# A transformer layer on one core: the waits at both ends of the attention, and the steps in which its output is turned

## The chip, the cores and the metric

The kernel runs on one core of a Trainium2 chip. A core has five engines that run side by side, each through its own list of instructions in order: TensorE (PE, matmuls; its weight loads are listed as PEld), VectorE (DVE), ScalarE (ACT), GpSimd (POOL) and SyncE (SP, which here only issues transfers). They wait for each other through semaphores. The metric is device time in microseconds, the median of several runs. A profile is one execution seen by the hardware profiler.

## What is computed

The reference is one pre-norm layer over 4 sequences of 1024 tokens with 256 features, in float32:

```python
x = x + attention(layernorm(x), q_w, k_w, v_w, o_w)  # 16 heads of 16, causal, ALiBi slopes
x = x + ffn(layernorm(x), ...)
# ffn: every token goes to one of 8 experts
eid = argmax(x @ centroids.T)
alpha = sigmoid(sum(x * centroids[eid]))
xln = layernorm(x) * ln_g[eid] + ln_b[eid]
out = x + alpha * (relu(xln @ w1[eid] + b1[eid]) @ w2[eid] + b2[eid])
```

## The kernel before, in words

The work runs in three stages. **The start**: eight chunks of 512 tokens (`CH` = 8) are normalised, turned (transposed on PE) and multiplied by the query, key and value weights. Queries and keys are split into three bfloat16 parts and put aside in memory; the score chunks of attention group 0 are already computed between chunks 4 to 7. The first multiplication (`chunk`, line 1961) waits for the turned input, one half copied by DVE (line 1317) and the other by ACT (line 946), and for all three weights at once (`weights_in`). ACT's first instruction of all is that copy.

**The attention**: 16 groups (`NG` = 16; 4 heads of one sequence each), each in 12 steps (`NS`). In step s of group n PE computes transposed scores (`exp_scores`, line 1705), ACT takes their exponentials (line 1024), POOL zeroes what lies above the diagonal (`select_causal`, line 826, in steps 0 to 3 and 8 to 11), and PE multiplies the result of two steps ago with the values (`values`, line 1724). In the same step PE computes four chunks of the plain scores of group n+1 (`score_chunk`, line 1684), of which DVE takes row maxima (`maximum`, lines 1242 and 1245): these are the maxima that group n+1 subtracts. Per step PE's order is: exp scores of the first two heads, chunks 0 and 1, exp scores of the other two, chunk 2, values, chunk 3, and then whatever else the step has.

The chunks and all smaller jobs of PE share three banks of PSUM in turn (`RING`), in the order that `ring_jobs` writes out by hand; a job waits (`ring_free`) until the job three places earlier has been read out by its reader.

A group's output is finished for query half 0 with step 3's values and for half 1 with step 11's. ACT copies it out (`copy_o`), PE turns it with four transposes (`turn_output`, job "out", line 1604), ACT copies the result (`copy_turned`, line 969) one step later, DVE takes the reciprocals of the row sums (`sum_reciprocals`, line 1250), and POOL scales (`attention_out`, line 818). Half 0 is turned in step 8 of its own group and half 1 in step 4 of the next.

In between, from group 4 on, the first six chunks of tokens pass through the output projection, the second normalisation and the choice of an expert, each over four groups: even groups carry the turning of the attention (steps 7 and 9), a projection and the ranks of another chunk; odd groups a projection, `turn_y` (steps 8 and 9), the affinities (`affinity`, step 10, line 1775, copied by `copy_afft`) and on POOL the packing of token rows (`pack`, lines 521 and 523, one piece a step in steps 8 to 11). At a group's end POOL runs `maxima_parts` (lines 747 to 755) for the group after, whose result PE turns at the end of step 0 (`turn_maxima`, line 1694).

**Behind the groups** the last two chunks go through the same path without cover, expert by expert lists are counted, and the packed rows are stored to memory (`store_packed`, line 1102) and gathered again. Three first tiles (`turn_first`, `up_first`, `turn_inner_first`, `down_first`; lines 2010 and 2027) of tokens known early are worked on between the small jobs. POOL gathers their rows (`gather_first`, line 835). The expert weights, 2 MB an expert, are loaded by SP at that time. Then 36 tiles of 128 tokens run through their experts (lines 2091 and 2101).

Of the kernel before, what the change touches and what calls it, by code (L numbers as in the profile page):

```python
# [83 lines left out]
OUT_TURN = (8, 4)  # L84
# [14 lines left out]
def ring_jobs():  # L99

    yield "maxima", 0, 0
    for n in range(NG):
        one, two, three, four = (chunk_in(n, stage) for stage in range(4))
        is_last = n == NG - 1
        for s in range(NS):
            if not is_last:
                for h in range(HG):
                    yield "chunk", n + 1, (s, h)
            if s == 0:
                yield "maxima", n, 1  # L110
            if s == 1 and two is not None:
                yield "proj", two, 1
            if s == OUT_TURN[1] and n > 0:
                yield "out", n - 1, 1
            if s == 5 and four is not None:
                yield "list", four, 0
            if s == 5 and three is not None:
                yield "rank", three, 0
            if s == 6 and not is_last:
                yield "maxima", n + 1, 0  # L120
            if s in (7, 9) and one is not None:
                yield "at", one, s // 8
            if s == OUT_TURN[0]:
                yield "out", n, 0
            if s in (8, 9) and two is not None:
                yield "yt", two, s - 8
            if s == 10 and two is not None:
                yield "affT", two, 0
            if s == 10 and is_last:
                yield "at", CH - 2, 0  # L130
            if s == 11:
                if one is not None:
                    yield "proj", one, 0
                if two is not None:
                    yield "aff", two, 0
                if is_last:
                    yield "at", CH - 2, 1
            if is_last and s in FIRST_JOBS:
                yield FIRST_JOBS[s], 0, 0
    yield "proj", CH - 2, 0  # L140
    yield "proj", CH - 2, 1
    yield "rank", CH - 3, 0
    yield "out", NG - 1, 1
# [56 lines left out]
OUT_AT = (OUT_TURN[0] + 1, OUT_TURN[1] + 1)  # L200
# [3 lines left out]
def layer_kernel(nc, x, wq, wk, wv, wo, cent, ln_g, ln_b, w1, b1, w2, b2,  # L204
# [9 lines left out]
    with ctx:  # L214
# [134 lines left out]
        weights_in = sem("weights_in")  # L349
# [227 lines left out]
        def _(sp):  # L577
# [8 lines left out]
            for i, w in enumerate((wq, wk, wv)):  # L586
                sp.dma_start(wqkv[:, i], w.rearrange("(c p) n -> p c n", p=P)).then_inc(weights_in, 16)
# [122 lines left out]
        def _(pool):  # L710
# [129 lines left out]
            def group(n, u):  # L840
# [3 lines left out]
                for s in range(NS):  # L844
# [4 lines left out]
                    if s == 10:  # L849
                        attention_out(n, 0)  # L850
# [22 lines left out]
                    if is_last and s in (9, 10):  # L873
                        gather_first(s - 9)
# [65 lines left out]
        def _(act):  # L940
# [55 lines left out]
            def group(n, u):  # L996
                one, two, three = (chunk_in(n, stage) for stage in range(3))
                for s in range(NS):
# [17 lines left out]
                    if s == OUT_AT[1] and n > 0:  # L1016
                        copy_turned(n - 1, 1)
                    if s == OUT_AT[0]:
# [52 lines left out]

            copy_xt(1, 0)
# [64 lines left out]
            copy_o(NG - 1, 1)  # L1137
            copy_rank(CH - 3)
            copy_turned(NG - 1, 1)
# [66 lines left out]
        def _(dve):  # L1206
# [174 lines left out]
            def group(n, u):  # L1381
                two, three, four = (chunk_in(n, stage) for stage in range(1, 4))
                for s in range(NS):
# [4 lines left out]
                    def between(h):  # L1388

                        for out, at in (((n - 1, 1), OUT_AT[1]), ((n, 0), OUT_AT[0])):  # L1390
                            if s == at and out[0] >= 0 and h == 2:
# [93 lines left out]
            residual(CH - 2, 0)  # L1485
            residual(CH - 2, 1)
            sum_reciprocals(NG - 1, 1)
# [114 lines left out]
        def _(pe):  # L1602
# [28 lines left out]
            pe.wait_ge(weights_in, 16 * 3)  # L1631
# [232 lines left out]
            def group(n, u):  # L1864
# [4 lines left out]
                for s in range(NS):  # L1869
# [25 lines left out]
                    if s == OUT_TURN[1] and n > 0:  # L1895
# [9 lines left out]
                    if s == OUT_TURN[0]:  # L1905
# [17 lines left out]
            def chunk(k, b, f):  # L1923
# [15 lines left out]
                def project_v(w):  # L1939
                    after(pe, v_sb, 2 * k + w - 1)  # L1940
# [14 lines left out]
                for i in range(4):  # L1955
                    m = (i % 2) * P
                    after(pe, resid_s, 4 * k + i - 3)
# [26 lines left out]
            values(NG - 1, 0, NS - 2)  # L1984
            project(CH - 2, 0)
            values(NG - 1, 0, NS - 1)
# [54 lines left out]
            turn_output(NG - 1, 1)  # L2041
# [18 lines left out]
            fill_list(CH - 3)  # L2060
            rank(CH - 1)
            count_rows()
            down_first(0, 0)
# [112 lines left out]
```

## Time and profile before

| | |
|---|---|
| median of 3 runs | 947.86 us (946.99 to 948.75) |
| the profiled execution | 950.27 us, of which its span on the core 948.5 us |
| PE busy | 908.2 us (96%) |
| DVE busy | 637.9 us (67%) |
| ACT busy | 532.4 us (56%) |
| POOL busy | 447.3 us (47%) |

The span is from the first to the last instruction on the core; what lies around it belongs to the execution but not to any engine. Busy time is the sum over an engine's instructions; the ends of matmuls are modelled, so a busy PE can contain short waits. The start runs to about 112 us, the groups to about 628 us, the tiles from about 683 us.

### The profile page before, as it was taken

The page shows a single profiled execution, that of the slowest core. Times are in us where ns is not written, and L with a number is a line of the kernel's source. Part 1 is how long each engine was busy: PE and PEld are TensorE (multiplying, and loading weights), DVE is VectorE, ACT ScalarE, POOL GpSimd, SP SyncE. Part 2 cuts the span into 40 slices and gives each one's busy share as a digit, 9 for nine tenths or more (in the row PEclk, how much of TensorE's full clock was granted, in tenths as well). Part 3 has the DMA queues.
Part 4 walks back from the last instruction along what each step waited for, and adds up shares of the span by engine and source line. Part 5 has one row for each costly group of instructions (what it writes and reads, how often), then busy time and mean ns, then how long its engine had stood idle before and what let it go on. Part 6 is the DMA issues. An engine that isn't in the chain of part 4 may idle for free.

```text
span 948.5 us, 19173 instructions
## 1 busy us (share of the span) xinstructions
PE 908.2 (96%) x6079; PEld 544.1 (57%) x6080; DVE 637.9 (67%) x2066; ACT 532.4 (56%) x912; POOL 447.3 (47%) x757
## 2 busy tenths in 40 slices
PE   8999999999999999999999999988999999999998
PEld 4655533333343444433433443455699999999997
DVE  4578788889888888888788888437544344434443
ACT  3554567667666666667567567645543444344342
POOL 4544422332257576667676685756322232232221
PEclk9999999999999999999999999999999999999999
DMA  7887556533652663455446423799211111111100
GB/s 241 193 244 145 150 67 70 69 38 37 87 70 41 97 69 60 78 69 78 80 50 97 82 29 73 252 337 284 91 48 51 40 53 52 49 41 51 45 23 4
DMA packets 68031, 88.57 MB, mean 93 GB/s; under 512 B 9916, under 2 KB 52271, under 8 KB 67763
## 3 DMA queue, kind: packets, MB, share of 16 engines
q1 hardware_dynamic: 60852, 71.36, 38.9%
q0 software_dynamic: 4992, 12.61, 4.5%
q10 hardware_dynamic: 2112, 3.68, 1.4%
q8 instruction: 38, 0.62, 0.3%
q14 instruction: 37, 0.30, 0.1%
HBM read 63.88 MB, written 26.10 MB: 95 GB/s over the span
## 4 chain that ended last, share of the span: by engine, by line
PE 80%; DVE 12%; POOL 2%; issue 2%; DMA 2%; ACT 1%; POOLq 0%; ACTq 0%; DVEq 0%
PE ps L2091 14%; PE ps L2101 13%; PE ps L1684 13%; PE ps L1724 13%; PE ps L1705 10%; DVE ps L1242 6%; PE ps L1961 5%; PE ps L1604 4%; PE ps L1755 2%; PE ps L1948 2%; DVE mx L1245 2%; DMA packed_tokens<-arena 2%; PE ps L2027 1%; DVE st L1339 1%; DVE arena L1227 1%
## 5 line engine op out<-in xcount | busy, mean ns | idle before, releaser
L1024 ACT ACTIVATE arena<-ps 128x1024 f32<-128x1024 f32 (+3 forms) x384 | 295.7, 813 | 113.3 <-PE ps L1705 111.5
L1242 DVE CUSTOM_DVE_ANT_0 ps<-ps,mask_home 128x512 f32<-128x512 f32 (+3 forms) x512 | 240.8, 513 | 39.2 <-PE ps L1684 36.9
L1684 PE MATMUL ps<-arena 99*128 99x512 bf16 (+3 forms) x768 | 229.1, 330 | 17.9 <-DVE mx L1242 10.4
L1684 PEld LDWEIGHTS ps<-arena 99*128 99x128 bf16 x768 | 73.0, 96 | 206.0 <-DVE mx L1242 84.7
L1705 PE MATMUL ps<-arena 102*128 102x512 bf16 (+3 forms) x768 | 188.1, 326 | 0.1
L1245 DVE TENSOR_REDUCE mx<-ps 128x1 f32<-128x512 f32 x256 | 165.6, 686 | 31.6 <-PE ps L1684 29.6
L1724 PE MATMUL ps<-arena 128*32 128x512 f32 (+3 forms) x1536 | 163.6, 498 | 0.0
L826 POOL TENSOR_SCALAR_AFFINE_SELECT arena<-arena 128x512 f32<-128x512 f32 x128 | 81.4, 636 | 151.0 <-ACT arena L1024 150.0
L2091 PEld LDWEIGHTS ps<-arena 128*128 128x128 f32 x1152 | 134.3, 192 | 1.9
L2091 PE MATMUL ps<-arena 128*128 128x128 f32 x1152 | 134.4, 275 | 0.0
L2101 PE MATMUL ps<-arena 128*128 x576 | 130.3, 379 | 0.0
L1176 ACT ACTIVATE arena<-ps,tabT 128x128 f32<-128x128 f32 x144 | 41.0, 368 | 149.0 <-PE ps L2091 149.0
L908 POOL DMA_INDIRECT arena<-packed_tokens,ids x36 | 37.5, 1041 | 171.2 <-DVE arena L1583 157.3
L2101 PEld LDWEIGHTS ps<-arena 128*128 128x128 f32 x576 | 106.6, 190 | 13.1
L1563 DVE TENSOR_SCALAR arena<-ps,tabT 128x128 f32<-128x128 f32 x144 | 40.6, 344 | 94.4 <-PE ps L2091 94.3
L1705 PEld LDWEIGHTS ps<-arena 102*128 102x128 bf16 x768 | 68.5, 98 | 33.7 <-ACT arena L1024 4.4
L1242 DVE DVE_READ_ACCUMULATOR2_ANT mx<- 128x1 f32 x512 | 71.9, 140 | 0.0
L1184 ACT COPY arena<-arena 128x2048 f32 x36 | 68.3, 1900 | 4.2 <-DMA packed_tokens<-arena 2.2
L1604 PE MATMUL ps<-identF,arena 128*128 128x128 f32 x417 | 63.8, 275 | 6.5 <-POOL arena L818 3.2
L1961 PE MATMUL ps<-arena 128*128 128x512 f32 x128 | 62.5, 610 | 2.0 <-ACT arena L946 2.0
L1724 PEld LDWEIGHTS ps<-arena 128*32 128x32 f32 x1536 | 30.2, 108 | 57.3 <-issue 40.2
L1604 PEld LDWEIGHTS ps<-identF,arena 128*128 128x128 f32 x417 | 49.2, 141 | 17.2 <-POOL arena L818 3.7
(216 smaller groups left out, 937.9 us busy)
## 6 DMA issues: line engine op xcount, KB each, us to landing
arena<-qk_parts SPq DMA_DIRECT2D x192, 128.0 KB
arena<-in_L_ffn_w_dram SPq DMA_DIRECT2D x16, 1024.0 KB, 11.8
qk_parts<-arena SPq DMA_DIRECT2D x32, 384.0 KB, 3.7
arena<-in_L_attn_x_dram SPq DMA_DIRECT2D x14, 512.0 KB, 5.0
packed_tokens<-arena SPq DMA_DIRECT2D x5, 1026.0 KB, 8.9
packed_tokens<-arena ACTq DMA_DIRECT2D x3, 1026.0 KB, 6.5
arena<-mrows SPq DMA_DIRECT2D x96, 4.0 KB, 1.7
b2r<-in_L_ffn_b_dram SPq DMA_DIRECT2D x1, 1024.0 KB
```

The source lines that it names most:

```text
L826: pool.affine_select(out=block_cols, in_=block_cols, pattern=[[0, HG], [1, P]], compare_op=ALU.is_ge, fill=0.0, base=0, channel_multiplier ...
L1024: act.activation(probs[s % 3][:, 2 * p:2 * p + 2, c:], ps[:, 2 * p:2 * p + 2, c:], ACT.Exp).then_inc(exp_s, 1)
L1184: act.copy(first[:, u], w_cols[:, bass.ds(e * EACH, DC * F)]).then_inc(first_s, 1)
L1242: dve.tensor_tensor_reduce(src, src, maskF[:, HALF - w:], 1.0, LOW, ALU.add, ALU.max, dst).then_inc(max_s, 1)
L1245: dve.tensor_reduce(dst, src, AX, ALU.max).then_inc(max_s, 1)
L1604: return pe.transpose(dst, src, identF[0:rows, 0:rows])
L1684: pe.matmul(ps[:, score_bank(n, s, h), 0:chunk_cols(s)], q_aug[u][0:KS, t // 4, h, (t % 4) * P:(t % 4 + 1) * P], k_aug[u][0:KS, h, c * HAL ...
L1705: mm = pe.matmul(ps[:, h, c:], k_aug[u][0:KE, h, kt * P:(kt + 1) * P], q_aug[u][0:KE, half, h, c:], start=True, stop=not (s in DIAG and st ...
L1724: mm = pe.matmul(ps[32 * h:32 * h + 32, 6, c:], v_grp[u][:, kt, h, :], probs[s % 3][:, h, c:], start=(kt == 0), stop=(s in (3, NS - 1)))
L1961: mm = pe.matmul(ps[:, 2 + i, :], wqkv[:, i // 2, c, m:m + P], xnT[:, f, c], start=(c == 0), stop=(c == DC - 1))
L2091: mm = pe.matmul(ps[:, 1 + b // 4, b % 4 * P:(b % 4 + 1) * P], first[:, u, c * F + b * P:c * F + (b + 1) * P], eT[:, u, c], start=(c == 0) ...
L2101: mm = pe.matmul(ps[:, 5 + u, 0:D], hT[:, b], w_cols[:, bass.ds(e * EACH + (DC * F + b * D), D)], start=(b == 0), stop=(b == FC - 1))
```

## The change

**At the start** each of the three weights has a semaphore of its own and is waited for just ahead of its first use; ACT gets a one-column copy as its first instruction, behind POOL's first memset.

**In the groups** half 0 of the output is turned in step 10 in place of 8 (in the last group still in step 8), half 1 in step 3 of the next group in place of 4. ACT's copy and DVE's reciprocals follow one step behind, in steps 11 and 4. POOL scales half 0 in step 11 in place of 10 (in the last group still in step 10) and half 1 in step 6 as before. In step 11 this puts `attention_out` behind `select_causal` and ahead of the last piece of `pack`.

**In the last group** POOL gathers the first two of the early tiles in steps 10 and 11, not in 9 and 10.

**Behind the groups** PE runs the last values ahead of the projection of chunk 6, turns the last output between the two halves of that projection and not behind `turn_first(0)`, and ACT's copy, DVE's reciprocals and the ring's order follow. The first half of `down_first(0)` is put ahead of the rank of the last chunk and of the row count.

```diff
 RING = (7, 4, 5)
-OUT_TURN = (8, 4)
+def out_turn(n, half):
+    if half:
+        return 3
+    return 8 if n == NG - 1 else 10
...
                 yield "proj", two, 1
-            if s == OUT_TURN[1] and n > 0:
+            if s == out_turn(n - 1, 1) and n > 0:
                 yield "out", n - 1, 1
...
                 yield "at", one, s // 8
-            if s == OUT_TURN[0]:
+            if s == out_turn(n, 0):
                 yield "out", n, 0
...
     yield "proj", CH - 2, 0
+    yield "out", NG - 1, 1
     yield "proj", CH - 2, 1
     yield "rank", CH - 3, 0
-    yield "out", NG - 1, 1
     yield "at", CH - 1, 0
...
-OUT_AT = (OUT_TURN[0] + 1, OUT_TURN[1] + 1)
 DIAG = [s for s in range(NS) if on_diagonal(s)]
...
-        weights_in = sem("weights_in")
+        weights_in = [sem(f"weights_in{i}") for i in range(3)]
         ident_in, tabs_in = sem("ident_in"), sem("tabs_in")
...
             for i, w in enumerate((wq, wk, wv)):
-                sp.dma_start(wqkv[:, i], w.rearrange("(c p) n -> p c n", p=P)).then_inc(weights_in, 16)
+                sp.dma_start(wqkv[:, i], w.rearrange("(c p) n -> p c n", p=P)).then_inc(weights_in[i], 16)
             load_x(0, 1)
...
                         attention_out(n - 1, 1)
-                    if s == 10:
+                    if s == out_turn(n, 0) + (2 if is_last else 1):
                         attention_out(n, 0)
...
                             pack(pool, two, (s - 6,))
-                    if is_last and s in (9, 10):
-                        gather_first(s - 9)
+                    if is_last and s in (10, 11):
+                        gather_first(s - 10)
                     if three is not None:
...
                         copy_at(CH - 2, 0)
-                    if s == OUT_AT[1] and n > 0:
+                    if s == out_turn(n - 1, 1) + 1 and n > 0:
                         copy_turned(n - 1, 1)
-                    if s == OUT_AT[0]:
+                    if s == out_turn(n, 0) + 1:
                         copy_turned(n, 0)
...
+            act.wait_ge(ones_s, 1)
+            act.copy(affT[:, 0:1], onesB[:, 0:1])
             copy_xt(1, 0)
...
             copy_o(NG - 1, 1)
+            copy_turned(NG - 1, 1)
             copy_rank(CH - 3)
-            copy_turned(NG - 1, 1)
             act.wait_ge(first_table_s, 1)
...
-                        for out, at in (((n - 1, 1), OUT_AT[1]), ((n, 0), OUT_AT[0])):
-                            if s == at and out[0] >= 0 and h == 2:
+                        for out in ((n - 1, 1), (n, 0)):
+                            if s == out_turn(*out) + 1 and out[0] >= 0 and h == 2:
                                 sum_reciprocals(*out)
...
             residual(CH - 2, 0)
+            sum_reciprocals(NG - 1, 1)
             residual(CH - 2, 1)
-            sum_reciprocals(NG - 1, 1)
             row_stats(CH - 2)
...
             pe.wait_ge(xt_half_sb, 1)
-            pe.wait_ge(weights_in, 16 * 3)
...
                         project(two, 1)
-                    if s == OUT_TURN[1] and n > 0:
+                    if s == out_turn(n - 1, 1) and n > 0:
                         turn_output(n - 1, 1)
...
                         turn_attention(one, s // 8)
-                    if s == OUT_TURN[0]:
+                    if s == out_turn(n, 0):
                         turn_output(n, 0)
...
                 def project_v(w):
+                    if k == w == 0:
+                        pe.wait_ge(weights_in[2], 16)
                     after(pe, v_sb, 2 * k + w - 1)
...
                     m = (i % 2) * P
+                    if k == 0:
+                        pe.wait_ge(weights_in[i // 2], 16)
                     after(pe, resid_s, 4 * k + i - 3)
...
             values(NG - 1, 0, NS - 2)
+            values(NG - 1, 0, NS - 1)
             project(CH - 2, 0)
-            values(NG - 1, 0, NS - 1)
+            turn_output(NG - 1, 1)
             project(CH - 2, 1)
...
             turn_first(0)
-            turn_output(NG - 1, 1)
             turn_attention(CH - 1, 0)
...
             fill_list(CH - 3)
+            down_first(0, 0)
             rank(CH - 1)
             count_rows()
-            down_first(0, 0)
             down_first(0, 1)
             fill_list(CH - 2)
```

## Rows read from the trace of the kernel before

**Rows 1.** the page, part 4: chain that ended last, by engine

```profile
PE 80%; DVE 12%; POOL 2%; issue 2%; DMA 2%; ACT 1%; POOLq 0%; ACTq 0%; DVEq 0%
```

**Rows 2.** instructions at the start: start us, us, engine, line, work [idle before]

```profile
8.14 1.28 ACT L946 ACT_TABLE_LOAD   x1 [8.00 <-PE ps L1604]
8.20 0.69 DVE L1317 COPY arena<-ps 128x512 f32<-128x512 f32 x1 [0.53 <-PE ps L1604]
...
9.44 0.58 ACT L946 COPY arena<-ps 128x512 f32<-128x512 f32 x1
...
10.17 8.80 PE L1961 MATMUL ps<-arena 128*128 128x512 f32 x16 [2.00 <-ACT arena L946]
...
23.14 7.03 PE L1961 MATMUL ps<-arena 128*128 128x512 f32 x16
```

**Rows 3.** stretches: length, engines busy (x instructions), PEclk, DMA share, GB/s

```profile
12.00:14.00 2.00, 2.00 (x4) 0.87 (x3) 0.67 (x3) 0.60 (x1) 1.21 (x2) 0.50 0.86 287
...
656.00:658.00 2.00, 2.00 (x7) 1.53 (x6) 1.96 (x7) 1.48 (x4) 1.76 (x2) 0.52 0.75 258
```

**Rows 4.** waits of PE from 118 to 600 us: total us, times, longest

```profile
PE ps L1684 <- ACT turned L969: 2.1, 5, 0.4
```

**Rows 5.** instructions of group 1, steps 9 to 11

```profile
164.52 1.89 DVE L1245 TENSOR_REDUCE mx<-ps 128x1 f32<-128x512 f32 x3 [0.29 <-PE ps L1684]
...
166.32 0.24 DVE L1250 RECIPROCAL rec<-turned 128x16 f32<-128x16 f32 x1
...
169.84 0.23 PE L1684 MATMUL ps<-arena 99*128 99x128 bf16 x1 [0.36 <-DVE mx L1245]
```

**Rows 6.** chain of work in group 1: start us, us, what

```profile
163.50 0.44 PE ps L1604 x4
```

**Rows 7.** instructions from step 9 of group 7 to step 1 of group 8

```profile
356.99 0.39 PE L1684 MATMUL ps<-arena 99*128 99x512 bf16 x1 [0.42 <-ACT turned L969]
...
361.97 0.62 POOL L818 TENSOR_TENSOR arena<-turned,rec 128x256 f32<-128x256 f32 x1
...
363.00 0.72 ACT L1024 ACTIVATE arena<-ps 128x256 f32<-128x256 f32 x2
...
363.80 0.64 POOL L826 TENSOR_SCALAR_AFFINE_SELECT arena<-arena 128x512 f32<-128x512 f32 x1
...
364.42 1.22 POOL L523 TENSOR_SCALAR arena<-arena,small 128x256 f32<-128x256 f32 x1
...
367.05 0.24 PE L1694 MATMUL ps<-identB,mparts 128*48 128x128 bf16 x1 [0.15 <-POOL mparts L755]
...
367.93 0.43 DVE L1242 CUSTOM_DVE_ANT_0 ps<-ps,mask_home 128x256 f32<-128x256 f32 x1
```

**Rows 8.** instructions from step 10 of group 15 on

```profile
622.92 1.09 ACT L1024 ACTIVATE arena<-ps 128x512 f32<-128x512 f32 x2
...
623.51 1.34 POOL L835 DMA_INDIRECT gat<-packed_tokens,ids  x1 [0.31 <-issue]
...
626.15 0.65 PE L1604 MATMUL ps<-identF,arena 128*128 128x128 f32 x4 [1.77 <-POOL arena L818]
...
637.56 3.72 PE L1755 MATMUL ps<-wo_home,arena 128*128 128x256 f32 x16 [0.73 <-ACT arena L975]
...
652.83 0.19 DVE L1356 TENSOR_REDUCE arena<-affs 128x4 f32<-128x32 f32 x1 [1.66 <-DMA packed_tokens<-arena]
...
654.68 0.19 PE L1790 MATMUL ps<-cumB,onesB 128*128 128x32 bf16 x1 [2.38 <-DVE cumB L536]
...
655.62 5.40 PE L2027 MATMUL ps<-arena 128*128 x16 [0.56 <-issue]
...
662.78 0.58 ACT L1125 COPY arena<-ps 128x512 f32<-128x512 f32 x1 [3.37 <-PE ps L2010]
...
667.99 3.72 PE L2027 MATMUL ps<-arena 128*128 x16 [0.55 <-ACT arena L1131]
```

**Rows 9.** chain of work behind the groups

```profile
636.93 15.80 DMA packed_tokens<-arena
```

## Prediction

> **What bounds the kernel now.** I read the page first: its chain of work that ended last lies on PE for 80% and on DVE for 12% [rows 1]. So time is won only where PE waits, or where DVE does in the stretches in which DVE leads. Then I read, for each of the three places of the change, the instructions in order of time with the idle time ahead of them, and beside them the chain and the waits.
>
> At the start the reader is to see one gap: PE's first multiplication begins at 10.17 us after 2.00 idle, released by ACT's copy at line 946 [rows 2]. That copy ran at 9.44 because a table load of 1.28 us stood ahead of it from 8.14; DVE's copy of the other half had ended at 8.20 + 0.69 = 8.89. The 16 multiplications then took 8.80 us, where the same 16 of the next chunk took 7.03 [rows 2]; the granted clock was 0.50 from 12 to 14 us, the 1.2 GHz level [rows 3].
>
> In the groups two patterns matter. In the early ones DVE leads from step 9 on: PE's third chunk of step 11 waits 0.36 us for a maximum [rows 5]. In the odd ones (5, 7, 9, 11, 13) PE waits 0.42 us in step 9 for `copy_turned`; it stands in ACT's list behind a copy of `turn_y` [rows 7]. The waits of the whole stretch show that this comes 5 times, 2.1 us in all [rows 4].
>
> Behind the groups PE waits four times for work that is in the wrong place in somebody's list [rows 8]: 1.77 us for POOL's scaling at 626.15, 0.73 for ACT's copy at 637.56, and 2.38 for the counts at 654.68, which hang on the 15.80 us store of packed rows [rows 9]: DVE idled 1.66 us for it at 652.83.
>
> **The start, worked out.** The early one-column copy takes the table load out of the path. ACT's copy then begins where the load began, at 8.14, and ends near 8.72; DVE's ends at 8.89 and is last. PE began 0.15 us behind the copy's end (10.17 less 9.44 and 0.58), so it begins at 9.04: gain 1.1 us. Splitting the weights' semaphore I cost at nothing: no idle time of PE here ends with a weight. Whether the granted clock falls again is the open price. It fell after PE had idled 2.00 us, from 8.17 on; with the change PE still idles about 0.9 there, to 9.04. If the clock stays at 2.4 GHz, 8.80 becomes 7.03, another 1.8 us at most; if a load becomes late instead, the 1.1 is lost. I take 1.1, bounds 0 and 2.9.
>
> **The groups, worked out.** One `turn_output` is 0.44 us of PE [rows 6], wherever it stands, so a move gains only where PE would have waited.
>
> *Early groups (0 to 3).* In step 9 DVE idles 0.29 us, held up by the transposes of step 8, and then spends 0.24 on the reciprocals [rows 5]. Both leave the stretch in which DVE leads; the transposes go to the end of step 10, where PE waits for DVE anyway. But the ring shifts: now the second chunk of step 11, not the third, waits for the last maximum of step 10, and PE has some 0.17 us of work behind it that was ahead of it. Gain 0.29 + 0.24 - 0.17 = 0.36 a group, 1.4 us for four. *Even groups (4 to 14)* have the transposes of `turn_attention` in steps 7 and 9 and less idle time of this kind; between nothing and 0.36 I take 0.2, six times: 1.2 us. In the last group the transposes of half 1 come in step 3, ahead of exponentials that ACT waits for: a loss of up to 0.44, which I take whole. Even and early groups together: -2.2 us.
>
> *Odd groups.* The wait of 0.42 [rows 7] goes, but `copy_turned` of step 11 again stands behind a copy that waits for PE (`copy_afft`), and PE's second chunk of step 11 waits for it: I estimate 0.3, so 0.1 is left. Then POOL. Before, its list ran 0.62 (scaling) in step 10, a piece of packing, `select_causal` at 363.80 (0.64), a piece of 1.22, and then the five small operations of `maxima_parts`, which ended at 367.05 (1.4 us after 364.42 + 1.22); PE's `turn_maxima` already waited 0.15 for them. With the scaling moved behind `select_causal` of step 11, that one cannot begin earlier to make room: it needs the exponentials that end at 363.00 + 0.72 = 363.72, and these I put at about 363.65, since what PE gains from the lost wait ACT spends on `copy_turned` ahead of them. So 363.65 + 0.64 + 0.62 + 1.22 + 1.4 = 367.55, about 0.5 us later than before. PE is late with the first chunk of step 1 by as much, and DVE, which had no idle time ahead of 367.93, is late with it; it has about 0.1 of slack up to step 3. Loss 0.45 in each of five groups: +2.2 us. Bounds: nothing, if POOL's list is quicker than I think, and the whole of what is behind `select_causal`, 0.62 + 1.22 = 1.84 a group.
>
> In odd groups the transposes of step 3 come ahead of a chunk that waits for DVE, and the ring holds them up until the same maximum: I take nothing for it. The groups together: -2.2 + 2.2 = 0.
>
> **Behind the groups, worked out.** *Gather.* POOL's gather took 1.34 us from 623.51, ahead of `select_causal` of step 10, whose exponentials had ended at 622.92 + 1.09 = 624.01 [rows 8]. With it one step later, the select and the scaling behind it begin 0.7 earlier (624.85 to 624.1), and so does PE at 626.15. *Order of the last output.* Its chain leaves PE's and ACT's path, but ACT still runs a rank copy, an exponential, a register load, two scalings and two copies in a row behind the projection, which itself ends 0.44 later; of the 0.73 I count 0.3. So the store starts 1.0 earlier. *The store.* If it keeps its 15.80 us, it lands 1.0 earlier; I take that, with nothing as the lower bound, and 1.66 more as the upper [rows 8].
>
> *The first half of `down_first(0)`.* Eight of the 16 matmul rows of 655.62 go into the wait of 2.38. Before, the 16 took 5.40 us at a granted clock of 0.52 [rows 3], after the wait and 0.56 more of idling; the same 16 of tile 1 took 3.72 [rows 8]. Moved, half of them (1.86) are hidden, and with the gap filled I expect the clock not to fall (5.40 - 3.72 = 1.68). That is 3.5; the next to be late is ACT, which had idled 3.37 for PE at 662.78, so I take 3.3. Bounds: 1.9 and 3.5. Together 4.3 us, bounds 1.9 and 6.2.
>
> **The sum.** -1.1 + 0 - 4.3 = -5.4 us: the profiled execution, 950.27 us with 1.8 around its span, would become 944.9. It lies 2.4 above the median of the runs shown, 947.86, from which I forecast 942.5.
>
> **Rivals.** (1) POOL is not late: select or packing slides into idle time, and the 2.2 us of the odd groups are not lost: 940.3. For it speaks that POOL is idle for half of the span; against it that its list was back to back here. (2) The clock falls on the split `down_first` too: 1.4 to 1.7 of the gain is gone, 944.1. For it speaks that the rows around it are still broken by short waits. (3) The slow stretch at the start is gone: 1.8 more, 940.7. Against it: PE still idles before it, if less. The Trainium skill ("TensorE: Matmul & The Clock Gate", "Part 1: The HAM clock gate") has the half clock as the default, and activity as what releases it; by that rule the slow stretch is only moved, and the fall at 0.52 behind a gap agrees. (4) The store lands well before it is needed and DVE is bound by the affinities instead: 1.66 more, 940.8. Against it stands the 15.80 us. The skill ("DMA: Bandwidth & Descriptors", "Queues, rings and completion order") has each DMA engine alternate between queues packet by packet, by which ACT's lone store beside SP's weights would not take that long; the trace does not agree. (5) The other side: PE waits in every odd group for the full 1.84 us behind `select_causal`, and DVE hands it on: 5 x 1.84 = 9.2, less 2.2 of the other groups and 5.4 of the ends: 949.5. It is slower than before once the wait exceeds 1.5 us a group. (6) Nothing: the start's gain is swallowed by the landing of the next input, and the end's by the lists that wait for the store: 947.9.
>
> **Chances and range.** Forecast 0.50, (1) 0.17, (2) 0.10, (3) 0.08, (4) 0.05, (5) 0.04, (6) 0.06. Runs of this kernel spread by about 0.2%, 1.9 us; what is nearer than that can't be told from no change. Faster by more: the forecast and rivals 1 to 4, 0.90; same 0.06; slower 0.04. For 8 in 10 the range takes in rivals 1 to 4 and, for the unknown prices of the store and the clock, 1.3 us below and 1.7 above them: 939.0 to 945.8.
>
> **What would show it.** Right: the table load begins before 3 us and the first row of line 1961 near 9.0; the 0.42 waits on `copy_turned` in step 9 are gone and smaller ones stand in step 11; `turn_maxima` behind odd groups waits 0.6 to 0.8 us for line 755; early groups are some 0.4 us shorter; line 2027 begins ahead of the count's wait and its 16 rows take 3.7 us in all; the tiles begin about 5 us earlier. Wrong: no longer wait at line 1694 (rival 1), a granted clock near 0.5 at 655 us (rival 2) or none at 12 us (rival 3). What would overturn the forecast is a new wait that comes in every group: 0.4 us in each of 15 is more than all the ends give.

## The result and the profile after

The changed kernel takes 947.15 us (median of 19 runs, 945.47 to 949.18) where the kernel before takes 948.53 on the same chip (19 runs). The ratio is 0.9982, with a 95% interval of 0.9974 to 0.9989: 1.0 to 2.5 us faster. Forecast were 5.4 us, and the time lies above the range. The profiled execution has a span of 946.2 us, 2.3 less than before. All lines behind the edits have moved by 5 to 11: 1604 is now 1611, 1694 is 1700, 1961 is 1971, 2010 is 2021, 2027 is 2038, 2091 is 2101.

The end of the chain is where a reader sees first that something new is in the way. By engine, the page's part 4 (ACT had 1% [rows 1]):

```profile
PE 78%; DVE 12%; ACT 3%; issue 2%; POOL 2%; DMA 2%; ACTq 0%; SPq 0%; POOLq 0%; DVEq 0%
```

**The start.** Instructions of the changed kernel, in order of time; they answer to [rows 2]:

```profile
0.82 1.28 ACT L1078 ACT_TABLE_LOAD   x1 [0.67 <-PEq L2175]
...
8.04 0.58 ACT L951 COPY arena<-ps 128x512 f32<-128x512 f32 x1 [5.74 <-PE ps L1611]
...
8.83 7.13 PE L1971 MATMUL ps<-arena 128*128 128x512 f32 x16 [0.78 <-DVE arena L1324]
...
21.13 7.13 PE L1971 MATMUL ps<-arena 128*128 128x512 f32 x16 [0.83 <-ACT arena L955]
```

The table load is out of the path, the first row came 1.34 us earlier, and the 16 took 7.13 us, not 8.80. The second chunk then waits 0.83 for ACT, so 2.0 us are won. In the stretch of [rows 3] the granted clock is 1.00:

```profile
12.00:14.00 2.00, 2.00 (x6) 0.89 (x5) 0.87 (x3) 0.60 (x1) 1.04 (x1) 1.00 1.03 353
```

**The groups.** Waits of PE from 80 to 620 us (total us, times, longest); the last answers to [rows 4], the second is new, and the first is longer than before:

```profile
PE ps L1700 <- POOL mparts L760: 3.9, 5, 0.8
PE ps L1611 <- DVE mx L1249: 3.4, 5, 0.7
PE ps L1690 <- ACT turned L974: 2.0, 5, 0.4
```

The first of them in the kernel before, in the same stretch:

```profile
PE ps L1694 <- POOL mparts L755: 1.0, 5, 0.2
```

Step 3 of group 7, and step 11 of it to step 1 of group 8 (beside [rows 7]):

```profile
338.20 0.63 PE L1611 MATMUL ps<-identF,arena 128*128 128x128 f32 x4 [0.68 <-DVE mx L1249]
...
339.58 0.57 DVE L1249 CUSTOM_DVE_ANT_0 ps<-ps,mask_home 128x384 f32<-128x384 f32 x1 [0.79 <-PE ps L1690]
...
361.15 0.64 POOL L831 TENSOR_SCALAR_AFFINE_SELECT arena<-arena 128x512 f32<-128x512 f32 x1 [1.49 <-ACT arena L1029]
361.75 0.62 POOL L823 TENSOR_TENSOR arena<-turned,rec 128x256 f32<-128x256 f32 x1
362.36 1.21 POOL L528 TENSOR_SCALAR arena<-arena,small 128x256 f32<-128x256 f32 x1
363.55 0.26 POOL L752 TENSOR_SCALAR nm<-mx 128x16 f32<-128x16 f32 x1
...
364.98 0.24 PE L1700 MATMUL ps<-identB,mparts 128*48 128x128 bf16 x1 [0.74 <-POOL mparts L760]
```

POOL runs selection, scaling, packing and maxima back to back, as forecast, and PE waits 0.74 instead of 0.15. Step 3 shows what was not forecast: the turn is held up by the maximum that frees its bank, the next exponent and plain scores stand behind it on PE, and then DVE itself runs dry for 0.79 us.

**Behind the groups.** The same kernel's instructions from group 15 on, beside [rows 8]:

```profile
625.25 0.66 PE L1611 MATMUL ps<-identF,arena 128*128 128x128 f32 x4 [0.98 <-POOL arena L823]
...
635.66 3.72 PE L1761 MATMUL ps<-wo_home,arena 128*128 128x256 f32 x16 [1.60 <-ACT arena L980]
...
649.27 0.17 DVE L1363 TENSOR_REDUCE arena<-affs 128x4 f32<-128x32 f32 x1
...
650.64 1.99 PE L2038 MATMUL ps<-arena 128*128 x8 [0.16 <-ACT arena L1138]
652.77 1.99 PE L2038 MATMUL ps<-arena 128*128 x8
...
657.09 0.56 ACT L1132 COPY arena<-ps 128x512 f32<-128x512 f32 x1
...
668.75 3.69 PE L2021 MATMUL ps<-arena,eT_first 128*128 x8 [0.42 <-issue]
...
670.26 3.70 ACT L1191 COPY arena<-arena 128x2048 f32 x2 [5.37 <-DMA packed_tokens<-arena]
673.86 0.58 ACT L1132 COPY arena<-ps 128x512 f32<-128x512 f32 x1
...
674.50 2.03 PE L1611 MATMUL ps<-identF,arena 128*128 128x128 f32 x10 [2.05 <-ACT arena L1132]
676.68 4.52 PE L2038 MATMUL ps<-arena 128*128 x16 [0.15 <-ACT arena L1138]
681.04 3.73 PE L2101 MATMUL ps<-arena 128*128 128x128 f32 x32
```

Up to ACT's copy at 657.09 all goes as forecast or better: it came at 662.78 before, 5.7 us later. The tiles, however, begin only 2.3 us earlier. The part of the kernel before that answers to the second half, not among the rows shown above:

```profile
665.37 0.37 ACTq L1102 DMA_DIRECT2D packed_tokens<-arena  x1
...
672.54 3.70 ACT L1184 COPY arena<-arena 128x2048 f32 x2 [2.23 <-DMA packed_tokens<-arena]
...
674.18 3.70 PE L2010 MATMUL ps<-arena,eT_first 128*128 x8 [0.41 <-issue]
...
683.30 3.73 PE L2091 MATMUL ps<-arena 128*128 128x128 f32 x32
```

From the third first tile (line 2010, now 2021) to the first late tile it was 9.1 us; now it is 12.3. The chain of the changed kernel has the reason:

```profile
659.66 9.72 DMA packed_tokens<-arena
```

The last store was issued 5.7 us earlier, but ACT's copies of expert weights (line 1191), which wait for it, began only 2.3 us earlier, and ACT's copy of PE's result stands behind them in its list. PE runs dry for 2.05 us, and while the rows at 676.68 run the clock is at the 1.2 GHz level for a time:

```profile
676.00:678.00 2.00, 1.85 (x6) 1.27 (x5) 1.51 (x6) 0.72 (x4) 0.65 (x1) 0.50 0.37 135
```

**Three marks.** To compare profiles I use three rows of PE: A, the first `turn_maxima` of all, in chunk 6 (88.99 before); B, that of step 0 of the last group (601.29); C, the first late tile (683.30). Behind C both kernels take 265.2 us. The marks of a row are those of one execution; the ratio is that of the medians, against the kernel before in the same series of runs.

| profile of | A | A to B | B to C | ratio to before (95%) |
|---|---|---|---|---|
| before | 88.99 | 512.30 | 82.01 | |
| changed | 87.08 | 513.43 | 80.53 | 0.9982 (0.9974 to 0.9989) |
| start alone | 87.16 | 512.29 | 81.19 | 0.9992 (0.9980 to 1.0005) |
| turns alone | 88.81 | 513.47 | 83.66 | 1.0020 (1.0010 to 1.0030) |
| turns back | 87.75 | 512.29 | 82.17 | 0.9986 (0.9975 to 0.9997) |
| scaling behind maxima | 87.54 | 510.66 | 83.37 | 0.9966 (0.9952 to 0.9980) |
| half 1 in step 4 | 88.22 | 511.49 | 80.76 | 0.9968 (0.9956 to 0.9980) |
| ACT's order | 87.88 | 513.47 | 78.79 | 0.9974 (0.9960 to 0.9988) |
| down projection back | 87.37 | 513.44 | 80.47 | 0.9992 (0.9977 to 1.0007) |
| last weights late | 88.67 | 513.47 | 83.10 | 1.0015 (1.0002 to 1.0027) |
| stores apart | 88.61 | 513.46 | 83.58 | 1.0013 (1.0000 to 1.0026) |
| half a store | 88.57 | 513.49 | 77.69 | 0.9967 (0.9954 to 0.9979) |
| three edits | 87.50 | 508.66 | 78.37 | 0.9915 (0.9897 to 0.9933) |
| three edits, end back | 88.11 | 508.58 | 81.56 | 0.9945 (0.9924 to 0.9966) |

The groups repeat to 0.06 us where their code is the same. The two ends do not: with the changed start A lies between 87.08 and 88.67, and with the changed end as it stands B to C lies between 80.0 and 83.4, 81.4 on average (five profiles: changed, turns back, scaling behind maxima, half 1 in step 4, and the last of the three under "The clock at the start"). With the end of the kernel before it lies between 81.2 and 83.7, 82.0 on average (five profiles too: before, start alone, turns alone, and the first two of those three, 81.47 and 81.81). So a difference of 1 to 2 us behind B between two single profiles shows little by itself.

### The profile page after: what moved, and what is told of

It is laid out like the page before. It is cut to its first block, busy times and chain, and to the rows that moved or that the text cites. A ratio compares the mean times of both kernels' runs of the same rounds, so it can differ in the third digit from the quotient of the medians.

```text
span 946.2 us, 19174 instructions
## 1 busy us (share of the span) xinstructions
PE 907.3 (96%) x6079; PEld 543.9 (57%) x6080; DVE 638.2 (67%) x2066; ACT 531.3 (56%) x913; POOL 447.2 (47%) x757
## 2 busy tenths in 40 slices
DMA packets 68030, 88.57 MB, mean 94 GB/s; under 512 B 9915, under 2 KB 52270, under 8 KB 67762
## 4 chain that ended last, share of the span: by engine, by line
PE 78%; DVE 12%; ACT 3%; issue 2%; POOL 2%; DMA 2%; ACTq 0%; SPq 0%; POOLq 0%; DVEq 0%
PE ps L2101 14%; PE ps L2111 13%; PE ps L1730 13%; PE ps L1690 12%; PE ps L1711 10%; DVE ps L1249 6%; PE ps L1611 4%; PE ps L1971 4%; PE ps L1761 3%; PE ps L1956 2%; DVE mx L1252 2%; DMA packed_tokens<-arena 1%; ACT arena L1029 1%; DVE arena L1234 1%; DVE mx L1249 1%
## 5 line engine op out<-in xcount | busy, mean ns | idle before, releaser
L831 POOL TENSOR_SCALAR_AFFINE_SELECT arena<-arena 128x512 f32<-128x512 f32 x128 | 81.4, 636 | 165.1 <-ACT arena L1029 164.1
## 6 DMA issues: line engine op xcount, KB each, us to landing
packed_tokens<-arena ACTq DMA_DIRECT2D x3, 1026.0 KB, 11.7
```

Of the source, the lines that this page charges most:

```text
L831: pool.affine_select(out=block_cols, in_=block_cols, pattern=[[0, HG], [1, P]], compare_op=ALU.is_ge, fill=0.0, base=0, channel_multiplier ...
```

## The experiments

**The change in parts.** First the start alone, and the turns alone, on the kernel before (edits as in the diff above).

> The kernel before with the start's two edits alone (the early one-column copy on ACT and a semaphore for each weight). Theory: PE's first projection begins near 8.9 us, takes 7.1 us at the 2.4 GHz level, the second chunk begins about 2 us earlier than 23.14, and these 2 us reach the end undiminished: 0.998 of the kernel before. Rival: the last store of packed rows lands when the DMA engines have worked off what stands before it, and the end gives half or more of it back: 0.999 or more.

Measured 0.9992 and a profile that is 1.83 us earlier at A, takes the same 512.29 through the groups, and 81.19 behind them. The 2 us exist in this profile, but the ratio allows at most 1.9 us, with 0.8 in the middle: the rival's number is nearer. Its mechanism is not shown, for the end gives nothing back in this profile (81.19 against 82.01).

> The kernel before with the moved turns alone (half 0 in step 10, half 1 in step 3, POOL's scaling of half 0 behind the selection of step 11). Theory, from the two traces: 11 early and even groups gain 0.27 us each, five odd groups lose 0.8 each, the last one 0.4: the last group begins about 1.1 us later than before, and the time rises by 1 to 1.5 us (1.001 to 1.0015). Rival, the prediction's account: gains and losses of the groups cancel, within 0.3 us.

Measured 1.0020: the turns make the kernel slower. From A to B it takes 1.17 us more than before. The prediction's zero for the groups is out.

> The changed kernel with the turns in steps 8 and 4 and POOL's scaling in step 10 again, start and end as changed. Theory: the last group begins about 1.1 us earlier than in the changed kernel, and what lies behind the groups is as there: 0.997 of the kernel before. Rival: the end is tied to the landing of the last store and swallows it: 0.998, like the changed kernel.

Measured 0.9986. The groups take 512.29, 1.14 less than in the changed kernel, but the time doesn't fall: behind B it took 82.17, with 6.63 us on the third down projection. Beside "start alone", timed on the same chip, this kernel has only the end's edits more: 948.79 against 948.86 us. As the lists stand, the edits behind the groups are worth nothing that can be measured, within some 1.6 us either way by the two intervals.

**The odd groups.**

```diff
-                    if s == out_turn(n, 0) + (2 if is_last else 1):
+                    if is_last and s == 10:
                         attention_out(n, 0)
...
                 if not is_last:
                     maxima_parts(n + 1, 1)
+                    attention_out(n, 0)
```

> The changed kernel with one edit: POOL's scaling of half 0 stands behind the five maxima operations at the end of a group, not ahead of them. Theory: those operations come 0.62 us earlier, line 1700 behind an odd group waits about 0.2 us as before the change, not 0.74 to 0.80, and five odd groups give back 0.45 to 0.5 each: the time falls by 2.3 us against the changed kernel (about 0.9957 of the kernel before). Rival: PE is held at that place by DVE's maxima anyway, and the wait only changes its name: less than 0.5 us.

The wait at line 1700 (here 1701) fell from 3.9 us to what it was before the change:

```profile
PE ps L1701 <- POOL mparts L760: 1.0, 5, 0.2
```

From A to B it is 2.77 us less than the changed kernel, a little over the 2.3 expected. The time fell less, 0.9966 against 0.9982: this profile has its last store issued 2.2 us earlier, and yet ACT's copies of weights begin at 670.30, where they began in the changed kernel.

```profile
657.46 11.97 DMA packed_tokens<-arena
```

The next edit is one line, `return 4` for half 1 where the change has 3.

> The changed kernel with one edit: half 1 is turned in step 4 again, half 0 stays in step 10. Theory: in odd groups the turn of step 3 was held up by the maximum that frees its bank, and behind it stood the next exponent scores; without it the 0.25 to 0.34 us that an odd group loses in steps 0 to 6 are gone, six times, 1.5 to 2 us in all, and the last group has its 0.4 us back: 1.9 to 2.4 us less than the changed kernel. Rival: the turn costs its 0.44 us wherever it stands, and what is won at step 3 is lost at step 4: the same time within 0.5 us, and the odd groups' loss lies in the step 10 alone.

From A to B 1.94 us less: the turn in step 3 costs what the theory says, and the rival falls.

**The end.** The first down projection is put back behind the counts:

```diff
-            down_first(0, 0)
             rank(CH - 1)
             count_rows()
+            down_first(0, 0)
             down_first(0, 1)
```

> The changed kernel with the first down projection whole again behind the counts, the rest of the end as changed. Theory: PE idles there for 1 to 2 us, the granted clock falls to 0.50 on the 16 rows as in the kernel before, the third group of first-tile work starts 3 us later, but the last store is issued later by less and the tiles begin within 1.5 us of the changed kernel's 681.0: the same time to 1.5 us more. Rival, the prediction's account: all of the 3.3 us is lost again, 950.5 where the changed kernel has 947.2.

The instructions of this kernel:

```profile
653.25 5.40 PE L2038 MATMUL ps<-arena 128*128 x16 [0.55 <-issue]
...
671.80 3.70 PE L2021 MATMUL ps<-arena,eT_first 128*128 x8 [0.40 <-issue]
...
681.28 3.73 PE L2101 MATMUL ps<-arena 128*128 128x128 f32 x32
```

The 5.40 us are back, the third first tile comes 3.05 us later than in the changed kernel, and the late tiles 0.24; 0.30 of both was there at B already. So the move wins 2.75 us at the third first tile, and none of it arrives at the late ones. The store shows the same: it is issued at 663.00, 3.3 us later than in the changed kernel, but takes 7.53 us and not 9.72, and so lands only 1.2 later. The ratio, 0.9992, agrees with "the same to 1.5 us more" and not with the prediction's 3.3.

The 5.40 us themselves do not come in every execution. With the same order of this work, the 16 rows took 3.71 us in start alone and 3.72 and 3.71 in the two profiles of the kernel before with half of the start's edits, behind 0.51 to 0.61 us of idling; there the clock had been at 0.50 for a time from 625 to 627 us on instead. In turns alone they took 6.59.

Next, ACT's list:

```diff
             lay_first(0, 0)
-            lay_first(1, 1)
             copy_first(2, 0)
             rectify_first(2, 0)
+            lay_first(1, 1)
```

> The changed kernel with one edit behind the groups: on ACT the copy of expert weights for the second tile stands behind the copy and the rectifying of the third first tile, not ahead of them. Theory: what the end gained up to 657 us was handed back because these two stood behind 3.7 us of copies that waited for the last store; with one copy fewer ahead of them the third down projection starts 1.5 to 2.2 us earlier than 676.68 and the time falls by as much. Rival: the gather of the first tile, issued at 670.30 behind the same store, is what PE waits for, and the gain is below 0.5 us.

```profile
670.46 3.69 PE L2021 MATMUL ps<-arena,eT_first 128*128 x8 [0.48 <-issue]
676.59 3.72 PE L2038 MATMUL ps<-arena 128*128 x16 [0.32 <-ACT arena L1138]
680.14 3.73 PE L2101 MATMUL ps<-arena 128*128 128x128 f32 x32
```

From the third first tile to the late ones 9.7 us, not 12.3. Behind B it is 78.79, 1.7 less, of which 0.8 is the clock, which does not fall on these rows (3.72 us, not 4.52); with ACT's list unchanged it held once too, in the last profile under "The clock at the start" (3.71). What belongs to the order alone is the time from the start of the weight copies to the third down projection: 4.6 us here and 4.7 with the three edits below, and 6.3 to 6.8 in the five profiles with the changed end as it stands. The ratio, 0.9974, is lower than the changed kernel's but its interval overlaps.

Is it the weights that slow the last store? The last expert's two loads are put behind it:

```diff
             sp.wait_ge(ot_ready, 2 * NG)
+            for f in range(2):
+                sp.wait_ge(pk_out[f], 16 * CH // 2)
             load_weights(7)
```

> The changed kernel with one edit behind the groups: the two loads of the last expert's weights (2 MB) are issued when the last two stores of packed rows have landed. Theory: the store issued at 659.66 took 9.72 us because the weights kept all DMA engines busy to about 664 us; without them it lands in 4 to 6 us, the ACT copies start before 666 us, the third down projection starts about 3 us earlier, and the time falls by 2.5 to 3.8 us. Rival: the order of ACT's list and PE's own first tiles set that start, and the time falls by less than 1 us; or the late weights are missed by the last tiles and it rises.

A miss, and slower, 1.0015. The chain has both reasons: the store took 9.02 us without those weights beside it, and they then ran into the gather of the first late tile, 6.86 us where the changed kernel's median is 3.6:

```profile
661.24 9.02 DMA packed_tokens<-arena
...
671.17 6.86 DMA arena<-packed_tokens,ids
```

So the weights' last 2 MB are not what holds the store. The changed kernel's own trace agrees: from 661 to 664 us ACT's queue, the stores, takes 98.7% of the DMA engines' time, and SP's, which carries the weights, 7.6%. The other candidate is the store ahead of it, issued 4.67 us earlier on the same queue. ACT waits for its landing:

```diff
                 act.wait_ge(score_s, j + 1)
+                if j == CH - 1:
+                    act.wait_ge(pk_out[0], 16 * CH // 2)
                 act.dma_start(pk_rows[j], ...)
```

> The changed kernel with one wait more: ACT issues the last store of packed rows only when the last but one has landed. Theory: the last store took 9.72 us because it ran into the one issued 4.67 us ahead of it on the same queue; apart, the first lands in 8 to 9 us and the second in the 6.5 us that it took in the kernel before, so the tiles begin no later than 681.0, and the time is within 1 us of the changed kernel's. Rival: each store is slow by itself, because of the weights beside it; then both waits add up, the last lands past 673 and the time rises by 3 to 6 us.

The first store took 9.06 us alone, the second 7.4; the first weight copy began at 673.90, the time rose to 1.0013. Both waits add up, as the rival has it: starting the second early was not wasted. The rival's reason, the weights, is not shown, since the last store took 9.02 us without them. What a shorter first store gives:

```diff
-                act.dma_start(pk_rows[j], pks[:, j % 2]).then_inc(pk_out[j % 2], 16)
+                rows = 2 if j == CH - 2 else TC
+                act.dma_start(pk_rows[j][:, 0:rows], pks[:, j % 2, 0:rows]).then_inc(pk_out[j % 2], 16)
```

Not shown here: SP fills the two row blocks left out with those of an earlier chunk, ahead of that chunk's own store.

> The changed kernel with half of the last but one store of packed rows left out behind the groups (two of its four row blocks get older rows, written at some 585 us, so that part of the output is not the reference's). Theory: the last store lands late because it stands behind the one 4.67 us ahead of it; with 0.5 MB less to write it lands 2.5 us earlier, near 667, ACT's copies of weights follow, and the tiles begin 2 to 2.5 us earlier than 681.0. Rival: the last store takes its 9 to 10 us whatever stands ahead of it, and nothing moves by more than 0.5 us.

```profile
661.18 7.81 DMA packed_tokens<-arena
```

The last store took 7.81, not 9.72, and 9.8 us lie between the third first tile and the late ones; behind B it is 77.69, 2.84 less than the changed kernel and below everything else measured. Of that, 1.9 are the store: issued as long after B in both, it lets ACT's copies of weights start 1.9 us earlier. Another 0.8 is the clock, which held on the third down projection (3.72, not 4.52). The theory holds, as far as one profile tells: from the first store's issue to the last one's landing it is 12.5 us here, and 14.4 to 14.8 in four of the five profiles with the changed end as it stands, 16.7 in the fifth.

**The clock at the start.** Three kernels, one execution each: the early copy alone on the kernel before, the weights' semaphores alone on the kernel before, and the changed kernel with the weights waited for together.

> The kernel before with the early one-column copy on ACT alone, the weights waited for together. Theory: PE's idle time ahead of the first projection shrinks from 2.00 to 0.8 us and that alone keeps the granted clock at 1.00: its first row begins near 8.9 us and takes 7.13. Rival: the three weights are not there at 8.9 us; PE then waits for the third and the row begins later, with the clock down again.

> The kernel before with a semaphore for each weight alone, without the early copy on ACT. Theory as above: PE still idles 2.00 us and begins near 10.17, but the 16 rows take 7.0 to 7.2. Rival, the idle time decides: 8.8 as in the kernel before.

> The changed kernel with the three weights waited for together at the start, as in the kernel before. Theory: the split is what keeps the granted clock up, as the single look at the early copy alone suggests: the first projection begins near 8.8 us and takes 8.6 to 8.8, with the clock at 0.50 somewhere from 9 to 14 us. Rival: that look was chance and the shorter idle time is enough: 7.13.

The early copy alone, and then the semaphores alone:

```profile
8.80 8.83 PE L1963 MATMUL ps<-arena 128*128 128x512 f32 x16 [0.78 <-DVE arena L1319]
```

```profile
10.12 7.11 PE L1964 MATMUL ps<-arena 128*128 128x512 f32 x16 [1.96 <-issue]
```

In the third the rows took 7.13. So the slow stretch came with 0.78 us of idling ahead of it and stayed away with 1.96; with the early copy in, it came without the split once and stayed away without it once. Neither theory holds. Over all profiles of this case it came in three (before, turns alone, the early copy alone), stayed away in the other two that lack one of the edits, and stayed away in all 12 that have both. What decides it stays open.

**All together.** Half 1 in step 4, the scaling behind the maxima, and ACT's order; and then the same with the end's edits undone.

> The changed kernel with half 1 in step 4, POOL's scaling behind the maxima operations and the changed order of ACT's list together. By the profiles of the three alone the groups become 4 to 4.5 us shorter and the end 1.7: if all of it reaches the end, 0.992 to 0.993 of the kernel before. Rival: the last store lands near 669 us however early it is issued, as it did in the kernel with the scaling moved, and only the order of ACT's list and some 1 to 2 us of the groups are left: 0.995 to 0.996.

941.90 us, 0.9915, about 8 us less than the kernel before and faster than both kernels. The groups are 4.77 us shorter than the changed kernel's, the end 2.16:

```profile
665.41 3.69 PE L2022 MATMUL ps<-arena,eT_first 128*128 x8 [0.40 <-issue]
...
666.29 1.90 ACT L1192 COPY arena<-arena 128x2048 f32 x1 [4.73 <-DMA packed_tokens<-arena]
...
668.10 0.58 ACT L1133 COPY arena<-ps 128x512 f32<-128x512 f32 x1
...
670.98 3.71 PE L2039 MATMUL ps<-arena 128*128 x16 [0.22 <-ACT arena L1139]
```

ACT's copy stands behind one weight copy only, PE waits 0.22 us, and the clock stays up. ACT's copies begin at 666.29, so the store did land earlier here, and the rival's fixed 669 us falls too.

> The kernel with the three edits (half 1 in step 4, POOL's scaling behind the maxima, ACT's order) with the end's own edits undone: gather in steps 9 and 10, the last output's transposes where they were, the whole first down projection behind the counts. Theory: once ACT's order is mended, the end's edits are worth what reaches the last store, 3 to 4 us, so this is 0.995 to 0.996 of the kernel before where the three edits with them were 0.9915. Rival: the last store lands no later without them, since then it starts when the others are through, and they are worth nothing here either: 0.991 to 0.993.

0.9945: without the end's edits some 3 us are missing, and B to C is 81.56 against 78.37. That agrees with the theory, that these edits win 3 to 4 us once the list behind the store lets it through, but does not show the size: the two intervals overlap (0.9924 to 0.9966 and 0.9897 to 0.9933), and the profile without them has the slow 5.40 us on the first down projection, which does not come in every execution.

## Why the prediction missed

**The start: -1.1 forecast.** The bound of 2.9 was named and rival 3 (no slow stretch) came true in this profile: -1.9 at A. Over the 12 profiles with both edits A is 87.9 on average, 1.0 us before that of the two in the table without them (88.99 and 88.81); the rest is lost between the chunks, where PE waits for ACT's `copy_xt` by a varying amount (0.8 us from 20 us to A here, 2.0 in the profile of half a store, whose A is 88.57). The Trainium skill ("TensorE: Matmul & The Clock Gate", "Part 1: The HAM clock gate") says that the same kernel can show more or fewer slow matmuls from one execution to the next; that agrees with the first down projection, whose rows took 3.71 to 6.59 us in the same order of work. Its rule that activity has to release the clock first agrees with what stands ahead of the first chunk: the twelve matmuls of line 1616 from 1.07 us on (512 columns in bfloat16) took 0.63 us each in the median and the shortest 0.47, where rows of that width take 0.38 to 0.39 in the groups. The trace's record of the clock, 1.00, begins at 5.9 us; ahead of that there is no record. That the slow stretch is then only moved, as the prediction took from it, did not come in this profile, where the clock stays at 1.00 from there to 674.9 us.

**Early and even groups: -2.2 forecast.** By the rows of line 1700 (1694 before) from group to group, the early groups gained 0.27 to 0.29 each where 0.36 was said, the even ones 0.19 to 0.38 where 0.2 was: 2.7 us together where 2.6 were said. The last group's loss of 0.44 came too: from B to the wait at 625.25 it is 24.74 us, and with half 1 in step 4 it was 24.25. This loss lies behind B.

**Odd groups: +2.2 forecast.** The wait for POOL came as worked out, 0.74 to 0.80 at line 1700 (0.6 to 0.8 said), and costs 0.45 a group from step 6 to the next step 0, to the digit; the step 11 wait for `copy_turned` is 0.40 (0.3 said). The step that failed is "in odd groups the transposes of step 3 come ahead of a chunk that waits for DVE, and the ring holds them up until the same maximum: I take nothing for it". The wait is the same, 0.68; but what stands behind the turn on PE is not only that chunk: the scores for ACT and the chunks that DVE needs next do too, so DVE idles 0.79 us. It costs 0.23 to 0.35 us a group between steps 0 and 6, and with half 1 in step 4 the stretch from A to B is 1.94 us shorter. The groups together came to +1.13 from A to B, and with the last group's 0.5 to +1.6, and not to 0.

**Behind the groups: -4.3 forecast, -1.5 from B to C in this profile**, which with the last group's 0.5 taken out is -2.0. Between the averages of the five profiles of either end it is -0.7. The gather (the wait at 625.25 is 0.98, not 1.77), the order of the last output (the store starts 2.6 us earlier, of which 0.9 are from ahead of it; 1.7 are more than the 0.3 forecast) and the split down projection (1.99 twice at full clock, where 5.40 stood) all came as worked out or better. Of the split's 3.5, though, 1.68 was the price of a slow stretch of the clock that in three of the seven profiles with the whole projection behind the counts did not lie there. Even rival 4 came: the store landed before it was needed, and DVE did not wait at 649.27. The step that failed is "the next to be late is ACT, which had idled 3.37 for PE at 662.78, so I take 3.3": I looked at the first wait behind the moved work and let everything behind it shift along. Three things there don't shift. The last store hangs on the one ahead of it, which was issued only 2.2 us earlier (half a store: the landing 1.9 us back). ACT's list has 3.7 us of weight copies that wait for that store ahead of a copy that PE waits for (ACT's order: 1.6 to 2.2 us less from those copies to the down projection). And PE, idle for them, can lose the clock (4.52 us for rows that take 3.72; 4.15 to 6.63 in four of the five profiles, 3.71 in one). "Down projection back" shows the size: 2.75 us won at the third first tile, none at the late ones. Rival 6 had the right place, "the end's by the lists that wait for the store", with a chance of 0.06 and without its working.

On the store, the Trainium skill ("DMA: Bandwidth & Descriptors", "Queues, rings and completion order") states that a transfer's semaphore increment is a write that lands only after every earlier write of the same DMA engine, across its queues. The half store agrees: 0.5 MB less ahead of it, and the last store lands 1.9 us sooner after its issue, though this run does not single out the semaphore's write as the reason. By its rule on alternating queues, packet by packet, the weights hold the store up only while their packets are there; beside the changed kernel's last store they took 18.0% of the engines' time from 658 to 661 us and 7.6% from 661 to 664, and the 9.02 us without them, 0.7 less, do not disagree.

What stays open is why the pair of stores takes 14.4 us from the first issue in the changed kernel and 16.7 with the scaling moved (652.77 to 657.46 + 11.97), and so whether the spread of 2 to 3 us at the end can be taken out. It is not a full DMA alone: from 664 to 667 us of the changed kernel, with the last store still to land at 669.4, the DMA engines are busy for half of the time and move 75 GB/s.

## What to carry to other kernels

A gain is followed to the end of the program, not to the first wait behind it: list what each engine still has in its queue there, ask which of it hangs on a transfer's landing, and whether that landing moves with the issue. A copy that the busy engine waits for doesn't belong behind work that waits for a transfer; three small changes of order here took the ratio from 0.9982 to 0.9915. And a small job moved ahead of a wait is not free on an in-order engine: what stands behind it is late by the wait, and it may be what the engine waited on needs next.

## What the hardware showed that was not expected

The granted clock at the start fell or held with no relation to the idle time ahead of it (0.78 us: both; about 2.0 us: both). The same 16 rows of the first down projection, behind 0.5 to 0.6 us of idling, took 3.71, 5.40 or 6.59 us. The last two stores, 1 MB each, took 11.7 and 9.7 us from issue to landing in the changed kernel, and the last took 9.02 with no weights in flight at its side.
